# A two-layer graph and expert model in one kernel: row-pair order at the last linear's end, stores on SyncE, 128 gate rows, pieces and turned tiles made earlier

### What does this kernel compute?

```python
xn = _layernorm(x)
x = x + gcn(xn, edge_index, W, b) + attention_0(xn, Wq, Wk, Wv, Wo, projection)
x = x + experts_0(_layernorm(x), router_gate, gate_w, up_w, down_w)      # capacity 391 per expert
xn = _layernorm(x)
x = x + sage_2_layers(xn, W_self0, W_neigh0, W_self1, W_neigh1) + attention_1(xn, Wq, Wk, Wv, Wo, P)
x = x + experts_1(_layernorm(x), w12, w3, gate_w)
...
# experts_0: each expert keeps its cap best tokens
gates = zeros((T, E)).at[arange(T)[:, None], topi].set(topw)
top_g, tok_idx = top_k(gates.T, cap)
# sage layer
mean = segment_sum(h[edge_src], edge_dst) * deg_inv[:, None]
return h @ W_self + mean @ W_neigh + b
```

### What does the change do?

The order of the last linear's second half becomes row pair by row pair, with the third and the fourth quarter of a pair one behind the other. `store_normed` moves from ScalarE's program to SyncE's, in both layers. The gate tile has 128 rows, cleared by GpSimd, of which 8 hold gates. In five linears (`k0`, `gcn`, `ws0` and the two of `linear_cols`) the first 3 or 4 pieces are made at the end of what precedes them. In the three linears that turn their rows, the turn of the next pair stands between the two row tiles of the pair before it.

```diff
+        by_quarter = [(q, b) for q in range(NQ) for b in range(NB)]
+        by_row = by_quarter[0:(NQ - 2) * NB] + [(q, b) for b in range(NB) for q in (NQ - 2, NQ - 1)]
...
-        gatesT = FR[0:E, B2:B2 + 4 * T].rearrange("p (a t) -> p a t", t=T)
+        gates_all = FR[:, B2:B2 + 4 * T]
+        gatesT = gates_all.rearrange("p (a t) -> p a t", t=T)
...
+                for m, (q, b) in enumerate(order):
+                    if lead is not None and m == 0:
+                        lead(0)
...
+                    for t in range(2):
+                        for kh in range(2):
+                            x = [h.rearrange("p (k t) -> p k t", k=4) for h in piece()]
...
+                            piece_used(mm, t + kh == 2)
+                        if lead is not None and q + t == 0 and b + 1 < NB:
+                            lead(b + 1)
+                    if between:
+                        between(m)
...
+            def norm_1(m):
+
+                q, b = by_row[m]
+                if b and q == NQ - 2:
+                    turn_pair(1, b - 1)
+                if b >= 2 and q == NQ - 1:
+                    turn_scores(1, b - 2)
+                if b and q == NQ - 1:
+                    route_pair(1, b - 1)
+
+            linear_rows("wn1", bias=False, between=norm_1, order=by_row)
             turn_pair(1, NB - 1)
...
+            def store_normed(layer, b):
+                for i in (2 * b, 2 * b + 1):
+                    sp.wait_ge(xn_ready, (1 + 2 * layer) * NT + i + 1)
+                    spread(sp, xn_d[i * R:(i + 1) * R, :], xn_tile(layer, i), xn_rt[b])
+                    spread(sp, acc[layer][i * R:(i + 1) * R, :], rows((B3, B1)[layer])[:, i, :], acc_init[layer])
...
-            counts()
+            counts(lambda c: store_normed(0, c - 2) if c >= 2 else None)
...
             linear(A["L1_gnn_W_neigh1"])
+            for b in range(NB):
+                store_normed(1, b)
...
+            pool.memset(gates_all.bitcast(F32), 0.0).then_inc(gz_ready, 1)
...
                     hi_piece(src)
+                    if lead and j % 4 == 3 and j // 4 + 1 < NB:
+                        lead(j // 4 + 1)
...
-            lo_pieces(row_pieces(B2), evac_v, lead=lead_x, after=edges)
+            lo_pieces(row_pieces(B2), evac_v, lead=lead_x, after=edges, then=row_pieces(B2)[0:3])
...
-            lo_pieces(row_pieces(B3), add_and_norm, first=EARLY)
+            lo_pieces(row_pieces(B3, by_row), add_and_norm, first=EARLY, order=by_row)
```

More of the change, by code:

```diff
@@ L213, in unit_parts, with row_pieces, unit_due @@
             return WH[:, u.place % 2, 0:UNIT], WH[:, u.place % 2, UNIT:2 * UNIT]
-        def row_pieces(at):
+        by_quarter = [(q, b) for q in range(NQ) for b in range(NB)]
+        by_row = by_quarter[0:(NQ - 2) * NB] + [(q, b) for b in range(NB) for q in (NQ - 2, NQ - 1)]
+        def row_pieces(at, order=by_quarter):
             return [cols(at)[:, 4 * kh:4 * kh + 4, i * R:(i + 1) * R]
-                    for q in range(NQ) for i in range(NT) for kh in range(2)]
+                    for _, b in order for i in (2 * b, 2 * b + 1) for kh in range(2)]
+        def unit_due(j, order):
+            if order is by_row and j >= (NQ - 2) * NPIECE:
+                return j == (NQ - 2) * NPIECE + 3
+            return j % NPIECE == 8
         def col_pieces(at):
@@ L404, in build @@
         lgT_full, lgT_copied = sem("lgT_full"), sem("lgT_copied")
-        rank_full, rank_used = sem("rank_full"), sem("rank_used")
+        rank_full, rank_used, gz_ready = sem("rank_full"), sem("rank_used"), sem("gz_ready")
         kp_used, kv_free, qp_used, acc_free = (sem(n) for n in ("kp_used", "kv_free", "qp_used", "acc_free"))
@@ L519, in turn_scores, with linear_rows @@
                     mm.then_inc(rt_full, 1)
-            def linear_rows(name, bias=True, lead=None, between=None):
+            def linear_rows(name, bias=True, lead=None, between=None, order=by_quarter):
                 mark[name] = v.n
[L524 to L547, removed]
@@ new lines, in linear_rows @@
+                opened = {}
+                for m, (q, b) in enumerate(order):
+                    if lead is not None and m == 0:
+                        lead(0)
+                    if b == 0:
+                        opened[q] = unit("split")
+                    w = [h.rearrange("p (k n) -> p k n", k=KD) for h in unit_parts(opened[q])]
+                    bank = two(v.take(pe))
+                    for t in range(2):
+                        for kh in range(2):
+                            x = [h.rearrange("p (k t) -> p k t", k=4) for h in piece()]
+                            for k in range(4):
+                                mm = three(bank[0:R, t, :], [h[:, k, :] for h in x],
+                                           [h[:, 4 * kh + k, :] for h in w],
+                                           kh + k == 0, kh * 4 + k == KD - 1)
+                            piece_used(mm, t + kh == 2)
[3 more added lines that the diff above has]
+                        between(m)
+                    if b == NB - 1:
+                        opened[q].end = (v_full, v.n)
+                        if bias:
+                            bias_end.append(v.n)
@@ L1023, in load, with counts @@
                 sp.dma_start(dst, src).then_inc(ws_full[u.stage % 2], 16)
-            def counts():
+            def store_normed(layer, b):
[3 more added lines that the diff above has]
+                    spread(sp, acc[layer][i * R:(i + 1) * R, :], rows((B3, B1)[layer])[:, i, :], acc_init[layer])
+            def counts(then=None):
                 for c in range(T // AC):
@@ L1031, in counts @@
                            at_rows[:, :, c * AC:(c + 1) * AC], wc_full[u.place % 2])
+                    if then:
+                        then(c)
             def bias(vec, q):
@@ L1094, in _ @@
             sp.wait_ge(scattered, 16 * GROUPS)
-            counts()
+            counts(lambda c: store_normed(0, c - 2) if c >= 2 else None)
             gate_w, up_w, down_w = A["L0_ffn_gate_w"], A["L0_ffn_up_w"], A["L0_ffn_down_w"]
             square(gate_w[0], 0)
+            square(up_w[0], 0)
+            store_normed(0, NB - 2)
+            store_normed(0, NB - 1)
             for e in range(E):
-                square(up_w[e], 0)
+                if e:
+                    square(up_w[e], 0)
                 square(gate_w[e], 1)
@@ L1311, in hi_piece, with hi_pieces @@
                 act.copy(hi, src).then_inc(xh_done, 1)
-            def hi_pieces(views, lead=None, extra=None, first=0):
+            def hi_pieces(views, lead=None, extra=None, first=0, order=by_quarter):
                 for j, src in list(enumerate(views))[first:]:
-                    if lead and j < NPIECE and j % 4 == 0:
-                        lead(j // 4)
-                    if j % NPIECE == 8:
+                    if lead and j == 0:
+                        lead(0)
+                    if unit_due(j, order):
                         next_unit()
                     hi_piece(src)
+                    if lead and j % 4 == 3 and j // 4 + 1 < NB:
+                        lead(j // 4 + 1)
                     if extra:
@@ L1347, in piece_at, with residual_piece, linear_residual @@
                 return (j - lag) // 4 if j >= lag and (j - lag) % 4 == 0 else None
-            def residual_piece(src, m):
+            def residual_piece(src, m, order=by_quarter):
                 if m >= 4:
                     act.wait_ge(res_used, NQ * NB * n_res[0] + m - 3)
-                spread(act, two(RB[0:R, m % 4, :]), dpair(src, *divmod(m, NB)), res_full[m % 4])
-            def linear_residual(at, src, lead=None, store=None, also=None, first=0):
+                spread(act, two(RB[0:R, m % 4, :]), dpair(src, *order[m]), res_full[m % 4])
+            def linear_residual(at, src, lead=None, store=None, also=None, first=0, order=by_quarter,
+                                then=()):
                 def store_piece(m):
@@ L1363, in extra @@
                     if m is not None and m + 4 < NQ * NB:
-                        residual_piece(src, m + 4)
+                        residual_piece(src, m + 4, order)
                     m = piece_at(j, 10)
@@ L1373, in linear_residual @@
                 for m in range(4):
-                    residual_piece(src, m)
-                hi_pieces(row_pieces(at), lead=lead, extra=extra, first=first)
+                    residual_piece(src, m, order)
+                hi_pieces(row_pieces(at, order), lead=lead, extra=extra, first=first, order=order)
+                for src in then:
+                    hi_piece(src)
                 if store:
@@ L1404, in split_rows @@
                                            scale=scale[0:R, i:i + 1]).then_inc(rh_done, 1)
[L1406 to L1410, removed]
             def scores_copied(layer, b):
@@ L1516, in heads @@
                 def heads(j):
+                    if g + j == 3:
+                        act.wait_ge(eq_used, GROUPS // 4)
```

(70 more changed lines are left out.)

### What does the profiler show before the change?

One profiled execution on the slowest core, in us unless ns is written; L12 is line 12 of the kernel. 1 busy time (PEld: TensorE's weight loads), 2 busy tenths in 40 slices (PEclk: granted clock), 3 DMA queues, 4 the chain that ended last, 5 costly groups with the idle time before them and its releaser, 6 DMA issues.

```text
span 3284.8 us, 52951 instructions
## 1 busy us (share of the span) xinstructions
PE 3038.4 (93%) x22168; PEld 2781.0 (85%) x22168; DVE 2020.4 (62%) x3533; ACT 1265.1 (39%) x2173; POOL 452.0 (14%) x327
## 2 busy tenths in 40 slices
PE   6999999999998899999599999999998999969998
PEld 6998897389975698888499998999998999948887
DVE  6986477977886645444466555766365653645665
ACT  4453055444421134333244334544134422424554
POOL 1033443443000111211000000000000000002222
PEclk9999999999999599999799999999999999978999
DMA  7322112133053256655621000462322333238997
GB/s 256 115 57 43 1 21 52 1 69 65 1 134 113 65 150 175 178 153 148 176 68 39 27 28 28 119 152 80 86 85 64 93 85 98 66 127 236 261 262 216
DMA packets 261917, 344.39 MB, mean 105 GB/s; under 512 B 40706, under 2 KB 223016, under 8 KB 259988
## 3 DMA queue, kind: packets, MB, share of 16 engines
q1 hardware_dynamic: 163351, 191.08, 19.5%
q0 software_dynamic: 43312, 77.14, 11.9%
q10 hardware_dynamic: 54989, 72.35, 7.4%
HBM read 264.10 MB, written 76.40 MB: 104 GB/s over the span
## 4 chain that ended last, share of the span: by engine, by line
PE 85%; DVE 8%; ACT 2%; issue 2%; ACTq 1%; DMA 1%; POOL 0%; DVEq 0%; SPq 0%; POOLq 0%
PE PV L479 18%; PE PV L480 18%; PE PV L481 18%; PE PV L592 5%; PE PS L479 3%; PE PS L481 3%; PE PS L480 3%; PE PV L862 2%; DVE b L2018 1%; PE PA L629 1%; PE PV L768 1%; DVE b_split L1720 1%; PE PV L808 1%; PE PA L783 1%; PE PS L783 1%
## 5 line engine op out<-in xcount | busy, mean ns | idle before, releaser
L479 PE MATMUL PV<-WH,b_split 128*125 128x256 f32 (+2 forms) x3708 | 1085.8, 293 | 96.0 <-DVE b_split L1720 76.0
L480 PE MATMUL PV<-WH,b_split 128*125 128x256 f32 (+2 forms) x3708 | 1072.6, 289 | 0.0
L481 PE MATMUL PV<-WH,b_split 128*125 128x256 f32 (+2 forms) x3708 | 1071.4, 289 | 0.0
L1720 DVE TENSOR_TENSOR b_split<-b,b_split 128x500 fp32r<-128x500 f32 x1040 | 688.9, 679 | 420.7 <-ACT b_split L1311 407.5
L1311 ACT CAST b_split<-b 128x500 fp32r<-128x500 f32 x1040 | 625.7, 612 | 781.8 <-PE PV L481 746.4
L479 PEld LDWEIGHTS PV<-WH,b_split 128*125 128x125 f32 (+2 forms) x3708 | 697.5, 188 | 121.2 <-issue 72.4
L480 PEld LDWEIGHTS PV<-WH,b_split 128*125 128x125 f32 (+2 forms) x3708 | 700.8, 189 | 10.1
L481 PEld LDWEIGHTS PV<-WH,b_split 128*125 128x125 f32 (+2 forms) x3708 | 697.8, 188 | 11.7 <-issue 0.2
L1709 DVE TENSOR_TENSOR WH<-WS,WH 128x1024 fp32r<-128x1024 f32 x292 | 344.6, 1222 | 126.1 <-ACT WH L1301 124.8
L1301 ACT CAST WH<-WS 128x1024 fp32r<-128x1024 f32 x292 | 291.6, 1050 | 162.2 <-PE PV L592 142.1
L479 PE MATMUL PV<-b_split,WH 128*128 128x250 f32 (+3 forms) x1136 | 335.9, 296 | 6.9 <-DVE b_split L1720 6.4
(11 more groups left out here) (289 smaller groups left out, 3542.9 us busy)
## 6 DMA issues: line engine op xcount, KB each, us to landing
WS<-in_L_ffn_w SPq DMA_DIRECT2D x46, 1024.0 KB
WH<-at_d SPq DMA_DIRECT2D x15, 1093.8 KB
WS<-in_L_ffn_gate_w SPq DMA_DIRECT2D x16, 1024.0 KB
WS<-in_L_ffn_up_w SPq DMA_DIRECT2D x16, 1024.0 KB
WS<-in_L_ffn_down_w SPq DMA_DIRECT2D x16, 1024.0 KB
b<-key_d POOLq DMA_DIRECT2D x4, 2560.0 KB, 9.2
WS<-in_L_mix_Wv SPq DMA_DIRECT2D x8, 1024.0 KB
WS<-in_L_mix_Wk SPq DMA_DIRECT2D x8, 1024.0 KB
```

The source lines that it names most:

```text
L479: pe.matmul(o, a[0], b[0], start=start, stop=False, **kw)
L480: pe.matmul(o, a[0], b[1], start=False, stop=False, **kw)
L481: return pe.matmul(o, a[1], b[0], start=False, stop=stop, **kw)
L1720: ve.tensor_tensor(lo, src, hi.bitcast(F32), ALU.subtract).then_inc(xl_done, 1)
```

### How long did it take before?

| What | Value |
| --- | --- |
| median of 3 runs | 3283.23 us |
| profiled execution, its own time | 3286.6 us |
| its span | 3284.8 us |
| TensorE matmul busy | 3038.4 us (93%) |
| VectorE busy | 2020.4 us (62%) |
| ScalarE busy | 1265.1 us (39%) |
| chain that ended last | PE 85%, DVE 8%, ACT 2%, issue 2% |
| mean granted TensorE clock | 0.955 |

### Faster or slower?

Faster: a run takes 2.3% less time than it did.

The changed kernel took 3207.79 us as the median of four runs (3204.80 to 3210.65), against 3284.47 us for the kernel before beside it (3279.61 to 3289.04). The ratio is 0.9767, with a 95% interval of 0.9748 to 0.9785. The profiled execution took 3205.25 us, its span 3203.5 us, and the mean granted clock rose from 0.955 to 0.970.

The account below looks back on a forecast made before the run. The prediction took TensorE to bound the kernel nearly everywhere, so only its idle time and slow stretches could be won. The terms 15 + 13 + 14 + 8 + 5 = 55 us gave 3228 us, range 3203 to 3252 us.

Parts of the forecast that it names:

- Earlier turns: In three linears that turn rows, turning a pair one tile earlier hides ScalarE's copies behind two pieces: 5 us each, 15 together.
- Pieces made ahead: At the starts of five linears, pieces made ahead give up to 4.9 us each; counted 2.6 each, so 13 us.
- End of the last linear: Last eviction to gate product falls from 26 to some 12 us, with stores on SyncE and earlier pairs turned: 14 us.
- Stores of layer 0: In layer 0, no store issuing ahead of the last two pairs' copies on ScalarE: 8 us.
- The gate stretch: Stretch of line 904: 128 rows lift the clock from 0.53, VectorE's 36.6 us then bound it; 5 us counted.
- The way to the other side: VectorE starves TensorE in the last linear's pairwise half, SyncE's stores delay loads: about 70 us, ending at 3300; slower 0.03.

### Why the sum came out 22 us short of the gain

The kernel gained 76.7 us (3284.47 to 3207.79 us), and the prediction said 55 us, for 3228 us. The direction held and the time lies near the low edge of the range. The main cause is idle time and half clock of TensorE (40.7 us less idle, and 40.6 us less busy for the same matmuls) that went with four things: earlier turns of row tiles, stores issued by SyncE in place of ScalarE, pieces made ahead, and 128 rows in place of 8 in the gate matmul. Put back one at a time, the earlier turns cost 26 us, the pieces made ahead 20 us, and the 8 gate rows 8 us; the stores on ScalarE together with the old order of the last linear cost 21 us. That is 75 of the 76.5 us that the ratio 0.9767 makes of 3283 us; by the medians the same four make 67 of 76.7 us. Each is known to some 8 us, so no large part is missing, but it is not shown that the parts do not act on each other.

- Earlier turns, predicted at 15 us as 5 us for each of three linears: this is the step that missed most. They gave 6.3, 8.7 and 12.7 us by the two traces, and with the turns put back alone the kernel took 3232.05 us. The mechanism was right, that two pieces cover ScalarE's copies. The size was wrong: one value bounded by VectorE's normalization was used for all three, though the third linear has no normalization in it. Its waits for pieces fell from 14.0 to 4.3 us, and one of those that went, of 4.9 us, had half clock behind it (a granted clock of 0.68 from 2545 to 2555 us of the kernel before). In the other two the waits for pieces fell by 9.4 and 11.1 us, but TensorE waited 4.0 and 2.5 us longer for ScalarE's copies of the turned tiles, so 5.4 and 8.6 us were left: near the 5 us in the first alone.
- Pieces made ahead, predicted at 13 us: the waits at the five starts were 14.5 us, so their size was right, but at two of them TensorE also ran on at half clock after the wait. With the pieces put back these two starts show a granted clock of 0.83 and 0.91, and 1.00 without; waits of 4.9 and 3.9 us cost 6.9 and 5.7 us. By the two traces the five starts gave 21.7 us. The prediction priced a wait by its length alone. The Trainium skill ("TensorE: Matmul & The Clock Gate", Part 1) says that the throttled state is the default and activity releases it. The trace agrees at these starts, with 1.00 where there is no wait, but in the gate matmul over 8 rows TensorE was busy in 43.0 of 43.9 us and stayed at 0.54, so there being busy was not enough.
- End of the last linear, predicted at 14 us: it gave 18 us, but not by the order. The prediction counted the earlier turned pairs as part of the gain and named a late last eviction as their price, but its 14 us are the whole of 26 less 12 us, so the price was not taken off. From the last eviction to the gate product 8.0 us passed and not 12. With the old order (quarter by quarter) and the stores on SyncE the kernel took 3206.84 us, ratio 0.9763 against 0.9767, so the order is worth nothing measurable. With the new order (row pair by row pair) and the stores on ScalarE it took 3246.39 us, as TensorE then waited five times for a PSUM tile, 24.8 us in all, while ScalarE spent over 5 us on each pair's stores; in the 10 us behind one such wait the granted clock was 0.67. The moved stores carry this gain.
- The Trainium skill ("DMA: Bandwidth & Descriptors", Issuing engines are not separate DMA queues) says that issuing from several engines saves only the sequencer's time to initiate a transfer, which is usually small beside the transfer itself. That time is indeed what was saved here, but a pair has eight issues that together hold ScalarE for over 5 us in the trace, ahead of copies that TensorE waits for.
- Stores of layer 0, predicted at 8 us for two pairs: the traces give 4.7 us. Only the last pair's stores stood on the path. Those of the pair before it ran while TensorE still had its last count products to do. No run put these stores back alone.
- The gate stretch (the matmuls that spread layer 0's gates), predicted at 5 us: it gave 7.6 us. The reason, that 128 rows lift the clock, was right: with 8 rows alone put back the stretch took 43.9 us at 0.54, with 128 rows 35.8 us at 1.00. From 43.6 us to VectorE's 36.6 us are 7.0 us, of which the prediction took off 2 us for what follows; that deduction was the mis-sized term. Up to VectorE's last comparison the stretch went from 45.9 to 38.3 us, and these 7.6 us were all kept behind it.
- The way to the other side, VectorE starving TensorE between the pieces and SyncE's stores holding back loads, did not show. The waits for the normalization in the pairwise half of the last linear were 5.1 us in all, the one long wait of TensorE for a transfer took 3.6 us where it was 3.8 us before, and the kernel did not lose measurable time against the old order.

### What carries over to other kernels?

An engine that both empties a PSUM ring and issues transfers makes the ring wait for the issues; count the issue time between two of its copies against the ring's depth, before anything is reordered around it. A reordering and a relief of an engine that come together have to be measured apart, since here the reordering alone, with ScalarE still issuing the stores, lost 17 us (21 us by the ratios) and added nothing measurable to the moved stores. A wait of 4 to 5 us of TensorE should be priced with the half clock that can follow it, here 2.0 and 1.8 us more.

### What did the runs show of the hardware?

With 8 contraction rows TensorE was busy in 43.0 of 43.9 us and was granted a clock of 0.54; with 128 rows, 120 of them zero, it was busy in 27.7 of 35.8 us and was granted 1.00. Being busy all the time did not bring the full clock there, and rows that add nothing to the sum did. I had counted on the clock, but not on its being full at the lower busy share. With everything else equal but these rows the kernel took 3212.54 us in place of 3207.79 us. That zero rows suffice is shown for this stretch alone, and how many are needed was not tried.
